# Four-head graph attention: the place of one ScalarE row among a unit's exponentials

**Trace summary.** One profiled execution on the slowest core, in us unless ns is written; L12 is line 12 of the kernel. 1 busy time (PEld: TensorE's weight loads), 2 busy tenths in 40 slices (PEclk: granted clock), 3 DMA queues, 4 the chain that ended last, 5 costly groups with the idle time before them and its releaser, 6 DMA issues.

```text
span 6109.5 us, 70270 instructions
## 1 busy us (share of the span) xinstructions
PE 4932.3 (81%) x23497; PEld 2951.4 (48%) x23497; DVE 3794.6 (62%) x7229; ACT 1630.4 (27%) x2765; POOL 3155.8 (52%) x2151
## 2 busy tenths in 40 slices
PE   5766666656889898989668979777766999999999
PEld 3444444434445575557566656673223333222266
DVE  6797668876676602130234520699996998777744
ACT  2111111112112201220122222127772002666521
POOL 5678888888888888888877877002220000000000
PEclk8878777777999998999877879889998999999999
DMA  7776666665444595559798866884433011222200
GB/s 191 153 143 137 122 128 122 129 96 63 6 11 18 18 125 33 16 7 125 83 191 89 90 51 72 175 174 121 112 102 74 29 29 28 82 81 82 79 11 28
DMA packets 558594, 523.44 MB, mean 86 GB/s; under 512 B 263641, under 2 KB 489874, under 8 KB 557159
## 3 DMA queue, kind: packets, MB, share of 16 engines
q1 hardware_dynamic: 295560, 427.91, 31.5%
q0 software_dynamic: 261696, 90.13, 23.7%
q10 hardware_dynamic: 1028, 1.52, 0.1%
HBM read 365.58 MB, written 153.75 MB: 85 GB/s over the span
## 4 chain that ended last, share of the span: by engine, by line
PE 52%; DVE 18%; issue 9%; SPq 7%; DMA 7%; POOL 6%; ACT 1%; DVEq 0%; ACTq 0%; POOLq 0%; PEldq 0%
SPq L188 6%; PE PS L2390 6%; PE PS L1448 6%; PE PS L1057 6%; PE PS L2227 5%; PE PS L1029 5%; DVE WORK L2031 4%; DVE MXS L2268 4%; PE PS L1754 3%; PE PS L1040 3%; DVE XT L545 3%; POOL sums L822 3%; DVE ROWS L545 2%; DMA WORK<-x_table,WORK 2%; PE PS L1254 2%
## 5 line engine op out<-in xcount | busy, mean ns | idle before, releaser
L760 POOL DMA_INDIRECT pairs<-PAIR_CNT,PAIR_IDX x1364 | 2150.1, 1576 | 491.2 <-issue 453.4
L545 DVE SCALAR_TENSOR_TENSOR XT<-PS,ROWS 128x1024 f32<-128x1024 f32 (+1 forms) x704 | 694.0, 1050 | 160.1 <-PE PS L515 159.7
L822 POOL DMA_INDIRECT sums<-WORK,XT x340 | 531.2, 1562 | 169.3 <-issue 100.8
L2461 DVE SCALAR_TENSOR_TENSOR WORK<-WORK 125x1000 f32<-125x1000 f32 x400 | 462.3, 1197 | 151.1 <-ACT WORK L2429 150.4
L632 PE MATMUL PS<-WORK,IDENT 125*125 125x256 f32 x680 | 277.3, 497 | 272.7 <-DMA WORK<-x_table,WORK 272.4
L2227 PE MATMUL PS<-ROWS 32*125 32x500 f32 x3200 | 451.0, 633 | 28.9 <-DVE MXS L2268 19.3
L2268 DVE TENSOR_REDUCE MXS<-PS 125x4 f32<-125x2000 f32 x200 | 438.9, 2236 | 24.1 <-PE PS L2248 20.0
L2019 POOL TENSOR_TENSOR WORK<-WORK,ROWS 125x500 f32<-125x500 f32 x100 | 126.0, 1260 | 630.8 <-ACT WORK L1983 630.8
L2429 ACT ACTIVATE WORK<-PS 125x1000 f32<-125x1000 f32 x400 | 380.0, 1002 | 237.8 <-PE PS L2378 237.8
L675 ACT ACTIVATE WORK<-PS 125x256 f32<-125x256 f32 x340 | 131.0, 385 | 1155.0 <-PE PS L632 1155.0
L515 PE MATMUL PS<-ROWS 128*128 128x512 bf16 x768 | 265.6, 471 | 212.0 <-DVE XT L545 154.3
(11 more groups left out here) (338 smaller groups left out, 8134.3 us busy)
## 6 DMA issues: line engine op xcount, KB each, us to landing
WORK<-pairs SPq DMA_DIRECT2D x400, 218.8 KB
pairs<-ROWS SPq DMA_DIRECT2D x75, 976.6 KB, 7.4
WORK<-pairs SPq DMA_DIRECT2D x48, 1093.8 KB
WORK<-pairs SPq DMA_DIRECT2D x80, 546.9 KB
pairs<-PAIR_CNT,PAIR_IDX POOLq DMA_INDIRECT x1364
WORK<-pairs SPq DMA_DIRECT2D x40, 382.8 KB
XT<-pairs SPq DMA_DIRECT2D x12, 1093.8 KB
mask_t<-ROWS SPq DMA_DIRECT2D x40, 273.4 KB
```

Source lines behind the costliest of these rows:

```text
L545: dve.scalar_tensor_tensor(junk[:, slot:slot + width // SUPER, :].rearrange("p a n -> p (a n)"), PS[:, bank + (0 if both else h):bank + (2 ...
L760: pool.indirect_dma_start(table, bass.IndirectOffsetOnAxis(idx[:, n:n + 1], 0), cnt[:, n:n + 1], None, compute_op=ALU.add).then_inc(sem(do ...
L822: pool.indirect_dma_start(sums[c], bass.IndirectOffsetOnAxis(SROW[:, k:k + 1], 0), SUMMED[:, k % 8, :], None, compute_op=ALU.add).then_inc ...
L2461: dve.scalar_tensor_tensor(E3[q % 8], E3[q % 8], 1.0, A3[n % 4][0:P].unsqueeze(1).to_broadcast([P, 2, CH]), ALU.min, ALU.mult).then_inc(se ...
```

**Starting point.**

| | busy in the span of 6109.5 us | busy from 4129 to 4585 us (456 us) |
|---|---|---|
| TensorE | 4932.3 us | 324.01 us |
| VectorE | 3794.6 us | 452.15 us |
| ScalarE | 1630.4 us | 340.14 us |
| GpSimd | 3155.8 us | 126.04 us |
| granted TensorE clock | | 0.99 of full speed |

**Task.**

```python
h = (x_flat @ W_gat).reshape(M, HEADS, NUM_EXPERTS)
a_src = (h * att_src).sum(-1)
a_dst = (h * att_dst).sum(-1)
e = jax.nn.leaky_relu(a_src[src] + a_dst[dst], negative_slope=0.2)
e_max = jax.ops.segment_max(e, dst, num_segments=M)
ee = jnp.exp(e - e_max[dst])
denom = jax.ops.segment_sum(ee, dst, num_segments=M)
alpha = ee / (denom[dst] + 1e-16)
msg = h[src] * alpha[:, :, None]
agg = jax.ops.segment_sum(msg, dst, num_segments=M)
```

**Modification.** Within a unit, ScalarE makes the next unit's rectified row after the first exponential, where before it made it after the third. Nothing else differs.

```diff
             for n in range(NC * T):
                 c, t = n // T, n % T
                 for h in range(4):
-                    if h == 3 and n + 1 < NC * T:
+                    if h == 1 and n + 1 < NC * T:
                         rectify(n + 1)
                     if h == 3:
                         act.wait_ge(sem("l2j_fourth"), n + 1)
```

**Predicted.** VectorE was taken to set the stage's pace; about 99 units x 0.41 us = 41 us saved gave 6113 - 41 = 6072 us. It predicted 6073 us, range 6060 to 6095 us.

**Effect.** Run time went down by 0.65%.

6077.98 us, the median of 5 runs (6066.12 to 6093.34), against 6113.26 us before: ratio 0.9935, 95% interval 0.9918 to 0.9952. The change made the kernel faster by about 0.65%. The medians alone stand at 0.9942 to one another, which lies in the interval.

What follows compares the result with a forecast made beforehand.

Steps and rivals of the forecast that it cites:

- VectorE sets the pace of the stage: In one unit, scores, product and next scores follow without gap on VectorE, 4.52 us from score to score; ScalarE has slack.
- The 0.41 us is contention with GpSimd: First score of a unit takes 1.14 us against median 0.727 because GpSimd's addition overlaps it by 0.60 us.
- The product is not disturbed: VectorE's product, overlapped by GpSimd's addition as well, keeps its 2.22 us; slowing in its later half was a smaller risk.
- The timetable: From a unit's first score: exponential 0.77, rectified row 1.42, scores end 2.03, addition 2.19 to 3.44, next scores 4.11 us.
- The margin between scores and addition: Between the scores' end at 2.03 and the addition's start at 2.19 us: 0.16 us, a smaller way to lose the gain.
- ScalarE's rows end in time: ScalarE's five rows of a unit end near 4.0 us, a whole unit before the product that needs them.
- The way to the other side: Addition lands wholly on a score: 1.0 us overlap, 0.59 us a unit more, about 6172 us; slower by over 0.5%: 0.03.
- The sum: Gain on VectorE's path in the stage: about 99 units x 0.41 us = 41 us; next stages only start earlier.

**Why the prediction was right.**

The main cause: GpSimd's addition of the fourth head overlapped the first VectorE score of every unit by 0.60 us and lengthened it from 0.73 to 1.14 us, in a stage where VectorE has no gap. Made two exponentials earlier, the rectified row releases the addition beside the product, which it does not disturb. One unit fell from 4.52 to 4.10 us from score to score, and the stage, from its first score to the end of its last product, from 452.18 to 414.93 us.

- **VectorE sets the pace of the stage: right.** Scores and product follow one another without a gap, before in every unit and after in all but one (the one wait, below), so each 0.4 us on a score went straight into the time.
- **The 0.41 us is contention with GpSimd: right, and shown from three sides.** With ScalarE's order left as it was and only the addition held back until the product, the unit took 4.10 us; with the addition left out, 4.10 us; with ScalarE's order changed but the addition pushed onto the scores, 5.10 us. So ScalarE's order matters only through the moment at which it releases GpSimd.
- **The product is not disturbed: right.** With the addition wholly beside it, it took 2.24 us (2.22 before), and the unit was as long as with no addition at all. The scores read two tensors in SBUF; the product reads one in SBUF and one in PSUM. The Trainium skill ("SBUF — State Buffer", section "Who interferes with whom") draws the line there: a VectorE instruction with two SBUF inputs contends with a GpSimd instruction that reads SBUF, one with at most one SBUF input outside the two-port modes does not. The trace agrees, with 1.14 against 0.73 us for a score and 2.24 against 2.22 us for the product; moving an operand to see whether its place is the reason was not tried.
- **The timetable: right, and less tight than it looked.** Forecast were, from the start of a unit's scores, the first exponential at 0.77, the rectified row at 1.42, the addition at 2.19 and the end of the scores at 2.03 us. Measured: 0.78, 1.40, 2.17 and 2.04 us. The margin between scores and addition, 0.16 us in the forecast, was 0.13 us. But an addition that starts beside a score already running leaves it as it is: in the kernel before, the last score ahead of the stage's first product ran from 4133.77 us and kept its 0.73 us, though an addition started at 4133.98. So, as an estimate, only an addition that starts before the third score does, at 1.30 us, would lengthen one, and 0.87 us lay between.
- **ScalarE's rows end in time: right, but the slack was misread.** They were to end near 4.0 us, "a whole unit" before the product that needs them. They ended at 3.90 us, and that product, the one after the next unit's scores, started at 6.05 us (4307.77). The slack is 2.15 us, about half a unit.
- **The way to the other side, an addition wholly on the scores, was priced at 0.59 us a unit above before: right as a price.** Forced by one more wait on GpSimd, it made the unit 5.10 us, 0.58 us above 4.52, and the kernel slower (ratio 1.0107, 1.0090 to 1.0124). It didn't happen by itself, since ScalarE can start a unit's first exponential only once that unit's first score is there, and so the addition starts only when the scores are done.
- **The sum: 41 us forecast, 37.25 us in the stage, 35 us between the medians.** The term of 0.41 us a unit was right: at the steady pace of 4.51 us before and 4.10 us after, the 98 units between the first product and the last pair are worth 40.5 us. One unit at the start of the stage before had been 0.6 us longer than the others, which adds to the gain. Two things that the sum left out took more than that back. At the start six scores run one behind the other; with the row made earlier two of them were lengthened by an addition instead of one, and the first product started 0.87 us later after the first score. And once VectorE waited for the edge counts, which cost 2.95 us.
- **The closeness of the total is in part luck.** The median came out 5 us from the forecast, but the kernel before, timed again later, took 6137.97 us instead of 6113.26 us. It is the length of the stage that shows the mechanism.

The one wait stands some 20 units into the stage after the change. TensorE (PE) sums the edge counts for the product; it had waited 3.48 us for their transfer from device memory (DMA), and VectorE then waited 2.23 us for TensorE:

```profile
4221.47 3.58 PE L1923 MATMUL PS<-WORK,IDENT 125*125 125x500 f32 x4 [3.48 <-DMA WORK<-pairs]
...
4225.17 2.24 DVE L2037 SCALAR_TENSOR_TENSOR WORK<-WORK,PS 125x2000 f32<-125x2000 f32 x1 [2.23 <-PE PS L1923]
```

It is VectorE's only wait for the counts in the stage (us in total, times, longest):

```profile
DVE WORK L2037 <- PE PS L1923: 2.2, 1, 2.2
```

In the kernel before, TensorE waited for the same transfers, but less, and VectorE, slower there, didn't feel it:

```profile
4221.48 1.94 PE L1923 MATMUL PS<-WORK,IDENT 125*125 125x500 f32 x4 [1.81 <-DMA WORK<-pairs]
```

The four matmuls took 3.58 us instead of 1.94: after the longer idle time the granted TensorE clock was 0.52 of full speed (4221.5 to 4225 us), the lower of its two levels, where before it was 1.00 (4221.4 to 4224 us). The longer matmuls account, as an estimate, for 1.64 of the 2.23 us. In the next unit the addition came late and fell on a score, which took 1.36 us instead of 0.73. With the addition held back until the product, and with it left out, the wait was there again, of 2.9 and 2.7 us: it comes with the shorter unit and not with the place of the row. The transfers of another table, 2.4 MB, were issued from 4205.11 us on, ahead of these; that they made the edge counts late was not tested.

**What to carry to other kernels.**

An engine that never limits a stage can still lengthen the instructions of the one that does. Where a busy VectorE shows one instruction of a kind longer than its equals, look for the GpSimd instruction that overlaps it, and move that one beside a VectorE instruction it doesn't disturb (here one with an operand in PSUM). The move can be made by whatever releases GpSimd, an earlier row on ScalarE or one more wait: both brought the unit to 4.10 us. A faster limiting engine may then meet a wait that its slowness had hidden, as VectorE did once here, for 2.2 us, with the edge counts.

**What the runs showed of the hardware that was not expected.**

The later of the two is held nearly to the end of the earlier, whichever engine it is. A score that started with 0.60 us of an addition still to run was 0.41 us longer; one that started with 1.19 us of it to run, where the addition was pushed onto the scores (4400.47 to 4401.66), was 1.00 us longer; one with 0.82 us, behind the one wait for the edge counts in the kernel after the change (4227.32 to 4228.14), was 0.63 us longer: each time 0.19 us less than the overlap. A score that was already running when the addition came was not lengthened (0.73 us); the addition was, by 0.36 us for an overlap of 0.50 us. The Trainium skill ("SBUF — State Buffer", section "Who interferes with whom") has it that whoever issues first holds the shared ports for the whole instruction and the other fully blocks (there of VectorE's two-port modes). The trace agrees in kind for the scores too, but for those 0.19 us; spans on GpSimd are rough.

The recorded length of a VectorE instruction isn't the time that it costs. With the addition left out, a product was recorded at 2.28 us, with the addition held back until the product at 2.33 us and with the change at 2.24 us, while in all three the unit took 4.10 us from score to score. Starts are the safer measure of a chain without gaps.
